# Attention scores: eight products of 32 rows in four row groups, in place of four of 64 rows

**Profile.** The page is one execution under the profiler, slowest core; times in us unless marked ns, Lnnn a source line. Parts: engine busy times, 40 slices in busy tenths (PEclk is TensorE's granted clock), DMA queues, the critical chain, the costliest instruction groups (busy, mean ns, idle before and its releaser), DMA issues. The chain is left out here.

```text
span 1012.5 us, 22575 instructions
## 1 busy us (share of the span) xinstructions
PE 868.2 (86%) x8493; PEld 671.6 (66%) x8508; DVE 756.4 (75%) x1668; ACT 610.9 (60%) x1124; POOL 563.0 (56%) x690
## 2 busy tenths in 40 slices
PE   5799999999688885888887678999999969999996
PEld 4577777777467764767776656777777754555564
DVE  4688887777376675666666568888788867999996
ACT  2466677665344441655555144766667758999995
POOL 3344766644035555255555486869988974444430
PEclk9799999999799998899999878999999999999997
DMA  7481799300012112445553475410000000000000
GB/s 243 67 312 76 299 371 362 148 1 2 1 50 84 72 68 95 145 143 165 170 168 123 146 245 84 70 17 3 2 2 2 3 1 11 27 24 25 27 32 26
DMA packets 49594, 98.97 MB, mean 98 GB/s; under 512 B 10064, under 2 KB 32208, under 8 KB 49488
## 3 DMA queue, kind: packets, MB, share of 16 engines
q1 hardware_dynamic: 36224, 71.79, 20.9%
q0 software_dynamic: 11648, 25.18, 8.4%
q10 hardware_dynamic: 1616, 0.58, 0.3%
HBM read 36.71 MB, written 60.82 MB: 96 GB/s over the span
## 5 line engine op out<-in xcount | busy, mean ns | idle before, releaser
L551 POOL TENSOR_TENSOR sm_a<-sm_a,mx_a 128x616 f32<-128x616 f32 x128 | 158.5, 1238 | 129.5 <-DVE mx_a L867 129.3
L1134 POOL DMA_INDIRECT mixed<-rep,qidx_f x92 | 91.2, 992 | 79.7 <-DVE rep L1634 55.0
L791 ACT ACTIVATE pr_a<-sm_a 128x616 f32<-128x616 f32 x128 | 91.4, 714 | 60.4 <-POOL sm_a L551 60.4
L860 DVE TENSOR_TENSOR sm_a<-pS_a,mask 128x616 f32<-128x616 f32 x128 | 101.0, 791 | 35.2 <-PE pS_a L702 35.2
L1128 POOL DMA_INDIRECT slots<-sx,idx_f x64 | 65.4, 1022 | 81.3 <-DVE idx_f L1527 64.2
L716 PE MATMUL pT_a<-ident,pr_a 128*128 128x128 f32 x640 | 96.3, 281 | 5.0 <-ACT rep L800 2.8
L867 DVE TENSOR_REDUCE mx_a<-sm_a 128x8 f32<-128x616 f32 x128 | 99.0, 774 | 0.0
L739 PE MATMUL pO_a<-aw,ot_a 128*128 128x256 f32 x256 | 74.2, 413 | 24.8 <-DVE ot_a L888 24.6
L702 PE MATMUL pS_a<-K,q_a 64*128 64x308 f32 x512 | 88.1, 464 | 0.0
L716 PEld LDWEIGHTS pT_a<-ident,pr_a 128*128 128x128 f32 x640 | 69.9, 141 | 23.4 <-issue 13.3
L739 PEld LDWEIGHTS pO_a<-aw,ot_a 128*128 128x128 f32 x256 | 44.3, 193 | 43.6 <-DVE ot_a L888 40.1
(11 more groups left out here) (306 smaller groups left out, 2455.9 us busy)
## 6 DMA issues: line engine op xcount, KB each, us to landing
slots<-sx SPq DMA_DIRECT2D x16, 2176.0 KB, 8.6
sx<-slots SPq DMA_DIRECT2D x23, 544.0 KB
x<-x_in SPq DMA_DIRECT2D x4, 1024.0 KB, 11.0
x<-mixed POOLq DMA_DIRECT2D x4, 1024.0 KB, 10.2
out_x<-x SPq DMA_DIRECT2D x32, 128.0 KB, 1.7
rep<-gu_in SPq DMA_DIRECT2D x10, 256.0 KB, 3.8
aw<-aw_in SPq DMA_DIRECT2D x2, 1024.0 KB, 7.0
ha<-mixed SPq DMA_DIRECT2D x2, 1024.0 KB, 6.9
```

The lines of the kernel that those rows point to most:

```text
L551: pool.tensor_tensor(heads, heads, mx[u][:, g, :].rearrange("p (h a) -> p h a", a=1).broadcast_to([P, HG, SK]), ALU.subtract).then_inc(shi ...
L791: act.activation(pr[u][:, g, 0:NS], sm[u][:, g, :], ACT.Exp).then_inc(exped, 1)
L860: dve.tensor_tensor(sm[u][:, g, :].rearrange("p (b h k) -> p b h k", b=2, k=SK), pS[:, 2 * g:2 * g + 2, 0:HS].rearrange("p b (h k) -> p b ...
L1134: pool.indirect_dma_start(dram["mixed"][:], bass.IndirectOffsetOnAxis(qidx[:, at:at + 1], 0), ys[q % 2][:, j, :], None).then_inc(out_moved ...
```

**Timings so far.**

- median of 3 runs: 1016.86 us (1012.48 to 1017.71)
- profiled execution, its own time: 1014.4 us
- its span: 1012.5 us
- TensorE busy: 868.2 us (86%)
- VectorE busy: 756.4 us (75%)
- ScalarE busy: 610.9 us (60%)
- GpSimd busy: 563.0 us (56%)
- score products (L702), x512: 88.1 us busy, 464 ns mean
- their weight loads, x512: 46.0 us busy, 194 ns mean
- mask and eviction (L860), x128: 101.0 us busy, 791 ns mean

**Reference program.**

```python
qh = split_heads(layernorm(x) @ wq + bq)              # [4, 16, 1024, 16]
logits = einsum('bhqd,bhkd->bhqk', qh, kh) / sqrt(16) # [4, 16, 1024, 77]
logits = logits + mask * -1e9                         # layer 1: where(mask, -1e9, logits)
attn = softmax(logits)
x = x + (einsum('bhqk,bhkd->bhqd', attn, vh) merged) @ wo + bo
# layer 0: x = x + experts(layernorm(x));  layer 1: x = x + quantised_mlp(layernorm(x))
```

**Change tried.** The keys are spread over four blocks of 32 rows (two heads) in place of two of 64 rows. A tile's scores become eight products of 32 rows and 154 columns; row group r writes bank r, with g = 0 and g = 1 side by side in it. Since both g share the banks, the products wait for both masks of the tile before, and one signal after the eighth product releases both masks. The spread keys have half their former size, and the 0/1 mask that spreads them is folded once more by GpSimd.

```diff
+ROWS_OF_HEADS = P // QH          # 4
+HQ = HG // ROWS_OF_HEADS         # 2 heads in a block
...
-            pool.tensor_tensor(sb["hmask"][:], sb["hm8"][:, 0:HG // 2], sb["hm8"][:, HG // 2:HG],
+            pool.tensor_tensor(sb["hm8"][:, 0:HG // 2], sb["hm8"][:, 0:HG // 2], sb["hm8"][:, HG // 2:HG],
+                               ALU.add).then_inc(s_c, 1)
+            pool.wait_ge(s_c, 10)
+            pool.tensor_tensor(sb["hmask"][:], sb["hm8"][:, 0:HQ], sb["hm8"][:, HQ:HG // 2],
                                ALU.add).then_inc(s_masks, 1)
...
-        HS = NS // 2
+        QS = HQ * SK
...
             def scores(t, u):
                 pe.wait_ge(q_sb, t + 1)
+                count(pe, masked, G * t)
                 for g in range(G):
-                    count(pe, masked, G * (t - 1) + g + 1)
-                    for half in range(2):
-                        own = slice(half * (P // 2), (half + 1) * (P // 2))
-                        mm = pe.matmul(pS[:, 2 * g + half, 0:HS], q[u][own, g * P:(g + 1) * P],
-                                       K[own, t // TB, g, :], start=True, stop=True)
-                    mm.then_inc(scored, 1)
+                    for r in range(ROWS_OF_HEADS):
+                        own = slice(r * QH, (r + 1) * QH)
+                        mm = pe.matmul(pS[:, r, g * QS:(g + 1) * QS], q[u][own, g * P:(g + 1) * P],
+                                       K[own, t // TB, g, :], start=True, stop=True, skip_group_check=True)
+                mm.then_inc(scored, 1)
...
             def mask(t, u, g):
-                dve.wait_ge(scored, G * t + g + 1)
+                dve.wait_ge(scored, t + 1)
...
-                dve.tensor_tensor(sm[u][:, g, :].rearrange("p (b h k) -> p b h k", b=2, k=SK),
-                                  pS[:, 2 * g:2 * g + 2, 0:HS].rearrange("p b (h k) -> p b h k", k=SK),
-                                  every.broadcast_to([P, 2, HG // 2, SK]),
+                dve.tensor_tensor(sm[u][:, g, :].rearrange("p (b h k) -> p b h k", b=ROWS_OF_HEADS, k=SK),
+                                  pS[:, :, g * QS:(g + 1) * QS].rearrange("p b (h k) -> p b h k", k=SK),
+                                  every.broadcast_to([P, ROWS_OF_HEADS, HQ, SK]),
                                   ALU.min if layer else ALU.add).then_inc(masked, 1)
...
             def q_out(t, u):
                 dve.wait_ge(q_ps, t + 1)
-                count(dve, scored, G * (t - 1))
+                count(dve, scored, t - 1)
...
-                    sb["K"], sb["V"] = own("K0", [P, B, G, HG * SK // 2]), own("V0", [P, B, G, CK, P // 2])
+                    sb["K"], sb["V"] = own("K0", [P, B, G, HQ * SK]), own("V0", [P, B, G, CK, P // 2])
```

More of the change, by code:

```diff
@@ L269, in keys_of @@
             spread = sb["K"][:, :, g, :].rearrange("p b (h k) -> p b h k", k=SK)
-            of = kt[:, g, :].rearrange("p (b a k) -> p b a k", a=1, k=SK).broadcast_to([P, B, HG // 2, SK])
-            own = sb["hmask"][:].rearrange("p (b h a) -> p b h a", b=1, a=1).broadcast_to([P, B, HG // 2, SK])
+            of = kt[:, g, :].rearrange("p (b a k) -> p b a k", a=1, k=SK).broadcast_to([P, B, HQ, SK])
+            own = sb["hmask"][:].rearrange("p (b h a) -> p b h a", b=1, a=1).broadcast_to([P, B, HQ, SK])
             eng.wait_ge(s_kc, g + 1)
@@ L312, in _ @@
             pool.iota(sb["spill_i"][:], pattern=[[GW, 2], [1, ST]], base=1 + TOPK * TOKENS, channel_multiplier=ST)
-            pool.wait_ge(s_c, 10)
+            pool.wait_ge(s_c, 11)
             pool.affine_select(out=sb["tri"][:], in_=sb["tri"][:], compare_op=ALU.is_ge, fill=0.0,
@@ L1659, in keys_of @@
                 spread = sb["K1"][:, :, g, :].rearrange("p b (h k) -> p b h k", k=SK)
-                of = kt[g].rearrange("p (b a k) -> p b a k", a=1, k=SK).broadcast_to([P, B, HG // 2, SK])
-                own = sb["hmask"][:].rearrange("p (b h a) -> p b h a", b=1, a=1).broadcast_to([P, B, HG // 2, SK])
+                of = kt[g].rearrange("p (b a k) -> p b a k", a=1, k=SK).broadcast_to([P, B, HQ, SK])
+                own = sb["hmask"][:].rearrange("p (b h a) -> p b h a", b=1, a=1).broadcast_to([P, B, HQ, SK])
                 dve.tensor_tensor(spread, of, own, ALU.mult)
@@ L1985, in build @@
         keep("hm8", [P, HG])
-        keep("hmask", [P, HG // 2])
+        keep("hmask", [P, HQ])
         keep("kmask", [P, CK, HG])
@@ L2024, in attention @@
                 attention_phase(nc, dram, sb, layer)
-        keep("K1", [P, B, G, HG * SK // 2])
+        keep("K1", [P, B, G, HQ * SK])
         keep("V1", [P, B, G, CK, P // 2])
```

**Outcome.** The edit saved 1.6% of the run time.

The changed kernel takes 999.76 us (median of 8 runs, 997.87 to 1001.35), the kernel before 1017.12 us in the same comparison (8 runs). The ratio is 0.9836, 95% interval 0.9815 to 0.9857: 1.6% faster, 17.4 us by the medians. The forecast was 1005 us with a range of 995 to 1014. The profiled execution has a span of 994.4 us, 18.1 us less than before.

A forecast was written before the change was run, and what follows sets the result against it. The prediction took one attention loop, scores included, to set the pace until VectorE becomes the limit. Gains of 8 + 2 + 2, about 12 us off the 1017.12 us before, gave 1005 us, range 995 to 1014.

The forecast's parts named there:

- The loop: Both attention stages: projection, transpose, scores, weighting and reciprocals set the pace, about 6.9 us a tile; gain 8 us in layer 0's last 16 tiles.
- The duration of the scores: Scores on TensorE: sixteen passes of 154 columns in four row groups take 0.80 us instead of 1.31 us.
- the forecast's case for slower: Scores' weight loads: sixteen go one after another, 1.7 us instead of 1.31 us, ending near 1040 us; chance of slower 0.08.
- The limit by VectorE: Tiles with early statistics (16 in layer 0, 24 in layer 1): only VectorE's 0.14 us a tile is gained, 5 us at most.
- The first mask: After a tile's scores: it still starts at 0.84 us, because it now waits for both groups.
- Layer 1: Its attention tiles: the wait occurs only 6 times, GpSimd and ScalarE stall VectorE too; half counted, 2 us.
- the sum: Whole kernel: gains in the attention tiles of 8 + 2 + 2, about 12 us.

**Why the prediction was right.**

The main cause is the length of the scores on TensorE, which fell from 1.31 to 0.81 us a tile because four row groups of the array (32 of its rows each) stream side by side in place of two groups of 64 rows. The columns streamed are the same in sum (8 passes of 308, or 16 of 154), so it is not that there is less to stream. With all eight products in one row group, and layout, shape and signals as in the changed kernel, the scores took 2.36 us, in two groups 1.32 us, and the kernel 1086.65 and 1020.05 us against 1009.46 us before the change (one run each; these two leave out the rows of the other heads). With the products issued twice over four groups the scores took 1.33 us and the kernel was 1.7% slower than before the change in place of 1.6% faster. That excludes the smaller keys, the new signals and the bank layout as the main cause.

- **The loop.** The forecast said that scores, weighting, reciprocals and projection form the loop that sets the pace. Right: in tiles 14 to 29 of layer 0, where VectorE had up to 0.7 us to spare, a tile went from 6.88 to 6.38 us, the whole 0.50 us by which the scores got shorter, 7.4 us in sum where 8 were forecast.
- **The duration of the scores.** Forecast 0.80 us, from 0.51 us for the four passes of a row group and 0.3 us of fill (the part that does not grow with the passes), measured 0.81 us. The rows it named give 1.31 - 0.84 = 0.47 us for four passes and so 0.84 us for the scores, so the hit to 0.01 us is in part luck; the later runs bear the 0.51 us out, with 0.13 us for each pass added to a group. The weight loads of four groups do run in parallel: four were under way in the first 0.05 us, and all sixteen were done in 0.58 us. So the forecast's case for slower, sixteen loads one after another in 1.7 us, did not come up. The Trainium skill, "TensorEngine Tiling (Array Packing)", under Key Properties, says that different tiles of the array can load weights and multiply in parallel; the trace agrees, with these numbers. The same page under Theoretical Speedup gives up to four times for 32 rows; here four groups against one gave 2.36 / 0.81 = 2.9, since about 0.3 us of fill is not divided (2.36 - 16 x 0.13 and 0.81 - 4 x 0.13).
- **The limit by VectorE.** The forecast said that where VectorE takes early statistics only its slack of 0.14 us a tile is gained. Right in kind, a little low: a tile there went from 6.88 to 6.67 us, 0.21 us in layer 0, 2.9 us in sum where 2 were forecast. (Its 40 tiles at 0.14 us are 5.6 us for both layers, not 5 at most.) The measured slack left out that VectorE's instructions overlap by about 0.1 us when the next one has nothing to wait for: the reciprocal step started 0.14 us after the statistics had ended before the change, and about 0.09 us ahead of their end after it. With the statistics moved into VectorE's wait for the scores, these tiles took 6.38 us too; the same move in the kernel before left 6.88 us.
- **The first mask.** It was said not to move, since one signal now covers all products. Right: it starts 0.88 us after the scores do, 0.84 us before the change. With longer products the single signal appears to cost: with the products issued twice the scores took 1.33 us, the mask started at 1.40 us, and tiles with early statistics took 7.19 us, not the 6.88 us that the old kernel needs for scores as long. Tiles without them took 6.90 us all the same. No run put a second signal back.
- **Layer 1.** Forecast 2 us, measured 3.5 us from its first to its last tile, with most tiles at 6.67 to 6.79 us and the irregular ones of 7 to 8.7 us nearly unchanged. The same stretch took 224.44 us in the kernel before but 222.96 us in the run of it with only the statistics moved, so up to 1.5 us of the 3.5 us may be variation. The forecast counted half the slack there as a guess; what limits these tiles was not isolated.
- **What the sum left out.** The spread keys have half their size, so GpSimd's multiplication that makes them takes 1.63 us in place of 3.31 us, VectorE's 0.79 us in place of 1.43 us, and a mask scaling of VectorE beside them ended sooner (1.50 us in place of 3.61 us; 2.58 us in every other run with the small keys). From the start of VectorE's multiplication to the statistics of the first tiles 6.34 us pass in both traces with the old keys and 4.74 to 4.76 us in all six with the small ones. The first tile came 1.4 us earlier in this pair of traces; in the two traces with the old keys it came at 53.06 and 55.33 us, in the three with small keys and short scores at 51.46 to 51.84 us. That the small keys cause it is read from the traces, not tried alone.
- **What can't be put down to the change.** 2.7 us of the 18.1 us between the two traces lie in the experts between the layers. That stretch took 344.40 us in the kernel before, 341.67 us in the changed kernel and, on another chip, 340.33 us in the kernel before with only the place of the early statistics moved and 340.30 us in the changed kernel with the products issued twice. So the old layout does not by itself make it longer, and no effect is read from the difference.

The attention loops gave 2.9 + 7.4 + 3.5 = 13.8 us where 12 were forecast, the stretch with the keys 1.4 us. That leaves about 2 us of the 17.4 us by the medians that no step here explains; the interval of the ratio is as wide. The prediction held because it asked of each group of tiles which engine would end the wait next, and did not multiply 0.50 us by 64 tiles, which would have given 32 us.

**What to carry to other kernels.**

Products with few contracted rows are worth cutting to 32 rows when each part can have its own row group: time went with the passes in the fullest group, 0.13 us each here. Each group also wrote a bank of its own; whether they could share one was not tried. Before counting such a gain on every tile, look where the next engine in the loop idles, stage by stage: that idle time is the ceiling, and a small operation moved into another wait of that engine can lift it (0.21 to 0.50 us a tile here). Joining several signals into one was free here while the products were short enough that the first mask did not start later, or where VectorE, which waits for it, had time to spare.

**What the runs showed of the hardware that was not expected.**

The row groups overlap in both orders of issue that were tried: with both products (four passes) of a group written one after the other, the scores took 0.83 us, 0.81 us in alternation, though a pass occupies its group for 0.13 us and sixteen passes in a single group took 2.36 us. If a pass could not start ahead of an earlier one that waits for its group, about 2.0 us would have been seen (an estimate: 13 x 0.13 + 0.3). The first four passes started about 0.013 us apart in that order and 0.007 us apart in alternation. That would fit passes that wait for their own group alone, but the trace does not name the row group of a pass, so how the order is resolved stays open. The Trainium skill, "TensorE: Matmul & The Clock Gate", under The mechanism, says that matmuls start and end strictly in program order; the 0.83 us do not fit that together with 0.13 us a pass in one group, and the measurement decides.
